# Half of the first sequence's exponentials moved into the fill turn, and the steps of a turn placed anew

### What is the reference?

```python
x = x + L0_attn(layernorm(x), Wqkv, Wout)      # rotary, window of 128 keys
x = x + L0_ffn(layernorm(x), ...)              # router, best 2 of 8 experts
x = x + L1_attn(layernorm(x), Wq, Wk, Wv, Wo)  # xpos rotary, causal, with biases
x = x + L1_ffn(layernorm(x), weight)           # ternary weight

# each attention, q and k of shape (16, 16 heads, 512, 16)
scores = einsum('bhqd,bhkd->bhqk', q, k) * scale
weights = softmax(where(allowed, scores, -inf), axis=-1)
out = einsum('bhqk,bhkd->bhqd', weights, v)
out = out.transpose(0, 2, 1, 3).reshape(B, T, D) @ Wout
```

### What was edited?

In both layers, groups 0 and 1 of sequence 0's main part (its T, PV, sums, flip and scale steps) run in turn -1, at positions from 0.45 on; turn 0 keeps groups 2 and 3, spread over its whole length. The maxima of sequence 0 end at 0.55 of turn -1 instead of 0.97, and all its "minus" steps lie in that turn. Beside this, most other steps of all turns have new positions: the norm, back, out and add steps, stats2, norm2, turn2, the router's steps and the expert weights' fetches, the gathers and mixes of layer 1. In layer 0 the eight scatters of a turn lie at 0.20 to 0.585 instead of 0.115 to 0.213, and each has a new wait: for all exponentials ahead of it in the order.

```diff
--- before.py
+++ after.py
@@ -147,69 +147,77 @@
     def turn(i):
         s, m, o = i + 1, i + 2, i - 1
         out = []
-        if 0 <= i < B:
-            out += [(0.05, ("minus", i, 1, 0)), (0.205, ("minus", i, 1, 1))]
-            main = main_steps(i)
+        if -1 <= i < B:
+            if i > 0:
+                main = main_steps(i)
+            elif i == 0:
+                main = [(2 * pos - 1, st) for pos, st in main_steps(0) if st[2] >= NG // 2]
+            else:
+                main = [(0.45 + 1.06 * pos, st) for pos, st in main_steps(0) if st[2] < NG // 2]
             out += main
+            if i > 0:
+                out += [(0.05, ("minus", i, 1, 0)), (0.19, ("minus", i, 1, 1))]
             done = {st[2]: pos for pos, st in main if st[0] == "PV" and st[3] == NT - 1}
-            for g in range(NG):
-                out.append((done[g] + 0.001, ("sums", i, g)))
+            for g in done:
+                out.append((done[g] + 0.001, ("sums", max(i, 0), g)))
                 if g < NG - 1:
-                    out += [(done[g] + 0.035, ("flip", i, g)), (done[g] + 0.055, ("scale", i, g))]
+                    out += [(done[g] + 0.035, ("flip", max(i, 0), g)), (done[g] + 0.055, ("scale", max(i, 0), g))]
         if 0 <= o < B:
-            out += [(0.02, ("flip", o, NG - 1)), (0.04, ("scale", o, NG - 1)), (0.065, ("back", o, 0)),
-                    (0.08, ("back", o, 1)), (0.10, ("out", o, 0)), (0.12, ("out", o, 1)), (0.13, ("add", o, 0)),
-                    (0.145, ("add", o, 1))]
-            if routed:
-                out += [(0.16 + 0.02 * t, ("stats2", o, t)) for t in range(NT)] + [(0.235, ("aggr2", o))]
-            else:
-                out += [(0.155 + 0.015 * t, ("stats2", o, t)) for t in range(NT)] + [(0.21, ("aggr2", o))]
+            out += [(0.02, ("flip", o, NG - 1)), (0.04, ("scale", o, NG - 1)), (0.08, ("back", o, 0)),
+                    (0.105, ("back", o, 1)), (0.13, ("out", o, 0)), (0.15, ("out", o, 1)), (0.155, ("add", o, 0)),
+                    (0.175, ("add", o, 1))]
+            out += [(0.185 + 0.015 * t, ("stats2", o, t)) for t in range(NT)] + [(0.235, ("aggr2", o))]
             if routed:
                 out += [(0.28 + 0.02 * t, ("norm2", o, t)) for t in range(NT)]
-                out += [(0.15, ("y", o)), (0.50, ("turn2", o, 0)), (0.52, ("turn2", o, 1)), (0.58, ("score", o)),
-                        (0.66, ("exp2", o)), (0.79, ("place", o))]
-                out += [(0.615 + 0.0175 * k, ("gates", o, k)) for k in range(20)]
+                out += [(0.18, ("y", o)), (0.54, ("turn2", o, 0)), (0.56, ("turn2", o, 1)), (0.64, ("score", o)),
+                        (0.736, ("exp2", o)), (0.842, ("place", o))]
+                out += [(0.70 + 0.0142 * k, ("gates", o, k)) for k in range(20)]
             else:
-                out += [(0.235 + 0.015 * t, ("norm2", o, t)) for t in range(NT)]
-                out += [(0.31, ("turn2", o, 0)), (0.325, ("turn2", o, 1)), (0.37, ("last", o, 0)), (0.385, ("last", o, 1)),
-                        (0.40, ("final", o, 0)), (0.415, ("final", o, 1)), (0.42, ("y", o))]
+                out += [(0.255 + 0.015 * t, ("norm2", o, t)) for t in range(NT)]
+                out += [(0.355, ("turn2", o, 0)), (0.37, ("turn2", o, 1)), (0.41, ("last", o, 0)), (0.42, ("last", o, 1)),
+                        (0.435, ("final", o, 0)), (0.445, ("final", o, 1)), (0.45, ("y", o))]
         if routed and 0 <= i - 2 < B:
-            out += [(0.115 + 0.014 * k, ("scatter", i - 2, k)) for k in range(2 * NT)]
+            out += [(0.20 + 0.055 * k, ("scatter", i - 2, k)) for k in range(2 * NT)]
         if routed:
-            for j, at in ((2 * i, 0.06), (2 * i + 1, 0.40)):
+            for j, at in ((2 * i, 0.14), (2 * i + 1, 0.40)):
                 if 0 <= j < NE * NW // WCOLS:
-                    out += [(at, ("fetch", j)), (at + 0.2, ("high", j)), (at + 0.21 + j % 2 * 0.02, ("rest", j)),
-                            (at + 0.24 + j % 2 * 0.05, ("keep", j))]
+                    out += [(at, ("fetch", j)), (at + 0.16, ("high", j)), (at + 0.17, ("rest", j)), (at + 0.20, ("keep", j))]
             if i == B:
                 out.append((0.03, ("pads",)))
         if 0 <= s < B:
-            lo, hi = 0.03, 0.97
+            lo, hi = (0.03, 0.97) if s else (0.03, 0.55)
             out += [(lo + (hi - lo) * (k + 0.5) / NS, ("S", s, k // NSG, k % NSG)) for k in range(NS)]
-            out += [(0.01, ("v", s)), (0.035, ("vcopy", s, 0)), (0.055, ("vcopy", s, 1)), (0.54, ("minus", s, 0, 0)), (0.68, ("minus", s, 0, 1))]
-        for n, at in ((m, -0.5),) * (m == 0) + ((m + 1, 0.55 if routed else 0.435),) * (0 <= m + 1 < B):
-            out.append((at, ("load", n)))
+            out += [(0.01, ("v", s)), (0.035, ("vcopy", s, 0)), (0.055, ("vcopy", s, 1))]
+            if s:
+                out += [(0.575 if mixed else 0.505, ("minus", s, 0, 0)), (0.68, ("minus", s, 0, 1))]
+            else:
+                out += [(0.30, ("minus", s, 0, 0)), (0.37, ("minus", s, 0, 1)), (0.56, ("minus", s, 1, 0)), (0.64, ("minus", s, 1, 1))]
+        for n, back in ((m, 1), (m + 1, 0)):
+            if not 0 <= n < B or n == m and m and not mixed:
+                continue
             if mixed:
+                steps = [(0.48, ("load", n)), (1.07, ("aggr", n))]
                 for t in range(NT):
-                    out += [(at - 0.165 + 0.025 * t, ("gather", n, 0, t)), (at + 0.125 + 0.02 * t, ("mix", n, 0, t)),
-                            (at + 0.135 + 0.025 * t, ("gather", n, 1, t)), (at + 0.285 + 0.02 * t, ("mix", n, 1, t)),
-                            (at + 0.365 + 0.02 * t, ("stats", n, t))]
-                out.append((at + 0.465, ("aggr", n)))
+                    steps += [(0.60 + 0.02 * t, ("gather", n, 0, t)), (0.76 + 0.03 * t, ("mix", n, 0, t)),
+                              (0.78 + 0.03 * t, ("gather", n, 1, t)), (0.91 + 0.025 * t, ("mix", n, 1, t)),
+                              (1.0 + 0.015 * t, ("stats", n, t))]
             else:
-                out += [(at + 0.25 + 0.02 * t, ("stats", n, t)) for t in range(NT)] + [(at + 0.33, ("aggr", n))]
+                steps = [(0.55, ("load", n)), (0.88, ("aggr", n))] + [(0.80 + 0.02 * t, ("stats", n, t)) for t in range(NT)]
+            out += [(at - back, st) for at, st in steps if n == 0 and back or n and int(at) == back]
         if biases and 0 <= m < B:
-            out.append((0.50, ("shift", m)))
+            out.append((0.70, ("shift", m)))
         if biases and m == 0:
             out.append((0.22, ("bias",)))
         if mixed and s == 0:
             out.append((0.0, ("quantise",)))
         if 0 <= m < B:
-            out += [(0.03 + 0.02 * t, ("norm", m, t)) for t in range(NT)]
-            out += [(0.18 if mixed else 0.20, ("turn", m, 0)), (0.195 if mixed else 0.215, ("turn", m, 1))]
+            out += [(0.12 + 0.015 * t if mixed else 0.125 + 0.015 * t, ("norm", m, t)) for t in range(NT)]
+            out += [(0.205, ("turn", m, 0)), (0.22, ("turn", m, 1))]
             for a in range(2):
-                p = 0.24 + 0.19 * a if mixed else 0.27 + 0.13 * a
+                p = 0.265 + 0.19 * a if mixed else 0.27 + 0.13 * a
                 out += [(p, ("project", m, a)), (p + 0.04, ("rope", m, a, 0)), (p + 0.065, ("rope", m, a, 1)),
                         (p + 0.15, ("part", m, a, 0)), (p + 0.21, ("part", m, a, 1)), (p + 0.27, ("store", m, a))]
-            out += [(0.70 + 0.04 * g, ("stack", m, g)) for g in range(NG - 1)] + [(1.0, ("stack", m, NG - 1))]
+            out += [(0.735 + 0.04 * g, ("stack", m, g)) for g in range(NG - 1)] + [(1.0, ("stack", m, NG - 1))]
         return out
 
     order = []
@@ -218,6 +226,7 @@
     bank_use = counted([st for st in order if not (st[0] in ("turn", "out", "turn2", "last") and st[2])],
                        ("v", "turn", "project", "out", "turn2", "score", "last"))
     flip_use = counted([st for st in order if st[0] != "minus" or st[3]], ("flip", "back", "minus"))
+    exps_before = {st: sum(other[0] == "T" for other in order[:n]) for n, st in enumerate(order) if st[0] == "scatter"}
 
     ctx = ExitStack()
     with ctx:
@@ -502,6 +511,7 @@
                         pool.wait_ge(padded, 16 * NE)
                     if r + 3 < B:
                         pool.wait_ge(stack_loaded[(r + 3) % 2][NG - 1], 32 * ((r + 3) // 2 + 1))
+                    pool.wait_ge(exp_done, exps_before[st])
                     pool.indirect_dma_start(
                         xs, bass.IndirectOffsetOnAxis(ap=row[r % 2][:, k, t:t + 1], axis=0),
                         rn[r % 2][:, t, :], None).then_inc(scattered[r % 2], 16)
```

### What did one profiled run look like?

How to read it: one execution, slowest core, us unless ns; L and a number is a source line. 1 busy time by engine, 2 the same in 40 slices (tenths; PEclk the granted TensorE clock), 3 DMA queues, 4 the chain that set the end, 5 groups by cost and what they waited for, 6 DMA issues and landing times. The chain is left out here.

```text
span 2994.0 us, 51310 instructions
## 1 busy us (share of the span) xinstructions
PE 2525.8 (84%) x17745; PEld 1714.5 (57%) x17918; DVE 1825.9 (61%) x5704; ACT 1379.6 (46%) x2419; POOL 925.3 (31%) x863
## 2 busy tenths in 40 slices
PE   3789888888888399999999925888888888888897
PEld 2455555555555288888888823444444544444454
DVE  3777877777775344444444436666666666666651
ACT  2456555555555133333333311555555555555554
POOL 2445445544542200000000044333334333343300
PEclk7899999999999699999999966999999999999998
DMA  4665766676452677777777535433333344444320
GB/s 128 201 195 177 226 200 189 185 226 194 152 160 82 201 246 253 241 254 256 237 253 262 194 124 160 122 114 114 116 115 114 117 119 119 118 128 119 100 72 15
DMA packets 261846, 493.73 MB, mean 165 GB/s; under 512 B 25608, under 2 KB 192904, under 8 KB 251656
## 3 DMA queue, kind: packets, MB, share of 16 engines
q1 hardware_dynamic: 243736, 437.07, 47.0%
q0 software_dynamic: 17904, 54.02, 5.3%
HBM read 301.48 MB, written 188.35 MB: 164 GB/s over the span
## 5 line engine op out<-in xcount | busy, mean ns | idle before, releaser
L625 ACT ACTIVATE a_pr<-a_bank 128x512 f32<-128x512 f32 (+1 forms) x1152 | 642.4, 573 | 665.7 <-PE a_bank L991 513.5
L879 DVE CUSTOM_DVE_ANT_0 a_junk<-a_bank,a_smask 128x256 bf16<-128x256 f32 (+3 forms) x1536 | 656.2, 461 | 382.9 <-PE a_bank L1088 381.0
L1088 PE MATMUL a_bank<-a_kst,a_qst 96*128 96x256 bf16 (+3 forms) x2048 | 457.2, 296 | 175.6 <-DVE a_nmax L879 122.4
L1114 PE MATMUL a_bank<-a_qst,a_kst 98*128 98x256 bf16 (+3 forms) x2048 | 439.0, 291 | 18.5 <-ACT a_pr L625 16.7
L1088 PEld LDWEIGHTS a_bank<-a_kst,a_qst 96*128 96x128 bf16 x2048 | 165.5, 100 | 430.6 <-DVE a_nmax L879 235.0
L1389 PE MATMUL e_bank<-e_xh,e_w 128*128 128x512 f32 x1248 | 390.9, 394 | 1.4 <-DVE e_xl L1370 1.4
L1132 PE MATMUL a_bank<-a_pr,a_va 128*32 128x256 f32 (+3 forms) x4096 | 354.9, 422 | 41.9 <-ACT a_pr L625 34.9
L991 PE MATMUL a_bank<-a_mask,a_identb 128*128 128x128 bf16 (+2 forms) x979 | 287.7, 294 | 0.0
L1114 PEld LDWEIGHTS a_bank<-a_qst,a_kst 98*128 98x128 bf16 x2048 | 183.8, 101 | 137.5 <-ACT a_pr L625 63.5
L1389 PEld LDWEIGHTS e_bank<-e_xh,e_w 128*128 128x128 f32 x1248 | 229.5, 189 | 48.8 <-DVE e_xl L1370 1.8
L1389 PE MATMUL e_bank<-e_xl,e_w 128*128 128x512 f32 x624 | 246.3, 395 | 0.0
(11 more groups left out here) (171 smaller groups left out, 4644.2 us busy)
## 6 DMA issues: line engine op xcount, KB each, us to landing
e_w<-ws_dram SPq DMA_DIRECT2D x39, 2048.0 KB, 9.4
a_parts_dram<-a_parts SPq DMA_DIRECT2D x224, 256.0 KB, 3.8
a_qst<-a_parts_dram SPq DMA_DIRECT2D x128, 384.0 KB, 6.9
a_kst<-a_parts_dram SPq DMA_DIRECT2D x128, 384.0 KB, 8.1
e_w<-ws_dram SPq DMA_DIRECT2D x39, 1024.0 KB, 6.2
a_parts_dram<-a_parts SPq DMA_DIRECT2D x32, 768.0 KB, 3.7
ws_dram<-a_ws SPq DMA_DIRECT2D x24, 1024.0 KB, 5.0
e_xg<-xs SPq DMA_DIRECT2D x39, 512.0 KB, 7.0
```

Of the source, the lines that this page charges most:

```text
L625: nc.scalar.activation(pr[b][:, h:h + per, :], TB_[at % 2][:, 0:per * w].rearrange("p (h w) -> p h w", h=per), ACT.Exp, scale=scale).then_ ...
L879: last = nc.vector.tensor_tensor_reduce(junk[:, at % 2, j * w:(j + 1) * w], SB_[at % 2][:, j * w:(j + 1) * w], smask[:, T - w:T], scale=-1 ...
L1088: last = nc.tensor.matmul(out[:, j * w:(j + 1) * w], q[0:ROWS, hh, qb * P:(qb + 1) * P], k[0:ROWS, hh, k0:k0 + w], start=not whole or j == ...
L1114: nc.tensor.matmul(out[:, j * w:(j + 1) * w], k[0:AUG, hh, b * P:(b + 1) * P], q[0:AUG, hh, q0:q0 + w], start=(j == 0), stop=False, skip_g ...
```

### How fast was the old version?

| what | before |
|---|---|
| time, median of 3 runs | 3000.09 us (2998.46 to 3000.59) |
| profiled execution, its own time | 2995.74 us |
| span of its profile | 2994.0 us |
| granted TensorE clock, mean | 0.93 |
| PE busy | 2525.8 us, 84% |
| DVE busy | 1825.9 us, 61% |
| ACT busy | 1379.6 us, 46% |
| POOL busy | 925.3 us, 31% |

### Did it help?

New time over old: 1.0072, so slower.

| what | before | changed |
|---|---|---|
| time, median of 8 runs | 2999.27 us | 3020.48 us (3014.87 to 3030.63) |
| ratio to before, 95% interval | | 1.0072 (1.0059 to 1.0085) |
| profiled execution, its own time | 2995.74 us | 3026.79 us |
| span of its profile | 2994.0 us | 3025.1 us |
| PE busy | 2525.8 us | 2542.6 us |

The kernel became 21 us slower. The profiled execution of the changed kernel lies above its median, so the two profiles differ by 31 us. Lines of kernel.py behind the changed function moved by 9 or 10: the exponentials L625 are now L635, the v copies L608 are L618, the scatters L505 are L515.

The account below looks back on a forecast made before the run. It took VectorE's maxima to pace the fill turns and TensorE to be the busier engine in turn 0. Savings of 7 + 6 = 13 us, plus 3 us from new positions, gave 3000 - 13 - 3 = 2984 us, range 2958 to 3008.

Parts of the forecast that it names:

- 13 us saved by the move: Both layers' fill turns and turns 0: moving half of sequence 0's main part saves 7 + 6 = 13 us net.
- this hazard: Layer 0's spread scatters on GpSimd: each waits for exponentials and may hold up part steps behind it; no separate size.
- turn 0 falls by 12 and by 10 us: Losing 12.4 us of matmuls, layer 0's turn 0 falls from 55 to about 43 us, layer 1's by about 10.
- the fill turns grow by 5 and 4 us: Fill turns (turn -1) grow 5 and 4 us: exponentials come only behind DVE's maxima, and matmuls may run at low clock.
- new positions, 3 us gained: Over some 32 turns, back steps further apart and scatters spread gain 3 us in all, very unsure.
- The stated way to a slower kernel: New positions cost 1 us a turn by later chains or blocked GpSimd, 32 against 13 saved: about 3019 us; slower 0.20.

### Why was the prediction wrong?

The prediction said 2984 us, made of 13 us saved by the move and 3 us by the new positions; the changed kernel took 3020.5 us (before 2999.3, ratio 1.0072).

**The main cause is the scatters' new wait for the exponentials: 28 us.** With that one wait taken out of the changed kernel and nothing else, it took 2992.7 us, ratio to the kernel before 0.9981 (0.9968 to 0.9995). The prediction named this hazard, that a scatter waiting for exponentials may hold up the part steps behind it on GpSimd, and then put it with everything else into one net term of 3 us gained. In ten of layer 0's turns the third of the eight scatters held GpSimd for 2.8 us until an exponential was done, the rope step came 2.2 us later (10.5 instead of 8.3 us behind the shift), ScalarE stood 4.7 instead of 2.5 us in front of the part copy, and these ten turns took 618 instead of 588 us. That it is this third scatter is read from the traces; only the wait of all eight together was taken out. GpSimd's waits ahead of the scatters summed to 193.9 us in a stretch of 650 us, but without the new wait they still summed to 154.3, for the stack's DMA. For the same reason there was little to save: the 130.4 us of such waits in the kernel before, which the prediction read as the scatters holding GpSimd, was this DMA wait and stays when the scatters are spread.

**The step "turn 0 falls by 12 and by 10 us" failed.** It divided the matmuls' busy time and took them off a turn that looked bound by TensorE (PE busy 46.5 of 55 us). The 55 us ran into the next turn: from v copy to v copy layer 0's turn 0 takes 47.4 us, with VectorE busy 33.6, so 12 us off would have left it next to full on VectorE. In the changed kernel turn 0 grew instead, from 47.4 to 53.6 us in layer 0 and from 62.6 to 65.7 in layer 1. With the move alone on the old positions, 3012.0 us, it grew too, to 52.5 and 63.7. Two things stood against it. The turn also prepares sequence 2 and takes the maxima of sequence 1, and these steps stayed (VectorE busy 33.4 us with the move alone). And the busy time of TensorE didn't fall with its work: in layer 0's turn 0 of the changed kernel, 252 recorded matmul instructions were busy 39.8 us at a granted clock of 0.81, where 351 had been busy 40.6 us at 1.00. With the maxima left spread and the same half moved, turn 0 took 48.6 us in layer 0 (no gain) and 58.7 in layer 1 (4 us gained).

**The step "the fill turns grow by 5 and 4 us" was near in layer 0, too small in layer 1, and lacked a reason.** In the changed kernel layer 0's fill ended 5.5 us later and layer 1's took 10.5 us longer (69.3 against 58.8). The prediction looked for the cost in the exponentials behind the maxima and in the low clock. But the maxima packed into the front of the turn cost without any of that: with them alone, and every exponential left in turn 0, the kernel took 3019.1 us, 21 us more than before. They delayed GpSimd's second rope step of sequence 1, which waits for VectorE, by 10 us (77.5 to 87.2), so the loads of that sequence's stack went out at 104.7 instead of 95.1 us, and turn 0 began with 10.2 us of PE waiting for that DMA. The preparation of the next sequence was in no term of the sum. In layer 1 the packing is the cause: with the maxima left spread and the exponentials moved, the stretch up to turn 1 lost 2 us instead of 10. In layer 0 it isn't the only one: there the stack was on time with the maxima spread, and fill and turn 0 lost 12 us all the same. There the prediction's own reasons show: in the fill PE waited 10.3 us for the minus step that closes the maxima and for its store, and at a clock of 0.71 the moved half added 7.8 us to TensorE's busy time, while it took only 3.1 from turn 0. That kernel took 3009.7 us, ratio 1.0041; no placing that was tried brought the 13 us.

**The term "new positions, 3 us gained" had the right sign only without the wait.** From the move alone to the changed kernel without the scatters' wait, 3012.0 to 2992.7 us, they gained 19 us. Layer 1's turns 1 to 13 fell from 929 to 900 us or less; layer 0's rose from 755 to 764.

**The stated way to a slower kernel** gave 3019 us, near the measured time, by chains or a blocked GpSimd costing 32 us against 13 saved. The blocked GpSimd was real and of that size (28 us). The 13 us saved were not, the move cost 15, and only the positions' gain of 19 us brought the sum back, so the near hit on the total is luck. (15 + 28 - 19 is 24 us where 21 were measured, because the kernel before took 2999.3 us beside the changed one and 2997.2 beside the others.)

What stays open: which of layer 1's new positions gained its 2 us a turn, how much of turn 0's length is the clock and how much the steps that stayed, and what the move costs in layer 0 beside the late stack. None was tried by itself.

### What carries over to other kernels?

When engines run one shared order, price a new wait by what stands behind it in that engine's queue, not by the engine's idle share or by the sum of its waits: as the traces read, 2.8 us at the third scatter cost more than 16 us at the first. Before moving work from a full turn into an idle one, find what ends each turn; here packing the maxima ahead of the next sequence's preparation made that preparation late, and with it the start of turn 0 (21 us by itself). And give a hazard that you can name a term of its own in the sum.

### What did the runs show of the hardware?

Taking matmuls out of a dense stretch didn't shorten TensorE's busy time there: with 351 instructions in 47.4 us the granted clock was 1.00, with 252 in 53.6 us it was 0.81 (1.00 is 2.4 GHz; the lower level is 1.2 GHz, so some of the stretch ran at the lower level), and the busy times were 40.6 and 39.8 us; 48 score matmuls of one shape took 275 ns each in the first and 343 in the second. The engine stood idle more in the second, 13.8 against 6.8 us, behind the stack's DMA and the maxima. In the changed kernel the low clock stands behind such an idle stretch (two stretches of 5 us in layer 0's turn 0: PE busy 2.39 us in the first, 4.82 in the second, at a clock of 0.86, then 0.50, the third number from the end):

```profile
110.00:115.00 5.00, 2.39 (x15) 1.31 (x16) 1.80 (x13) 1.20 (x3) 0.00 (x0) 0.86 1.00 247
115.00:120.00 5.00, 4.82 (x25) 2.79 (x24) 3.29 (x16) 3.13 (x6) 0.00 (x0) 0.50 1.04 252
```

The Trainium skill states in "Advanced Engine Details and Errata", section "Clock Domains", that the array's clock on trn2 is gated to 1.2 GHz when idle; the rows above agree in direction.
